# Expert layer of a two-layer decoder: up projection with the weights as the stationary operand

**Profile.** How to read it: one execution, slowest core, us unless ns; L and a number is a source line. 1 busy time by engine, 2 the same in 40 slices (tenths; PEclk the granted TensorE clock), 3 DMA queues, 4 the chain that set the end, 5 groups by cost and what they waited for, 6 DMA issues and landing times.

```text
span 2270.3 us, 63482 instructions
## 1 busy us (share of the span) xinstructions
PE 1769.9 (78%) x20877; PEld 1366.0 (60%) x20877; DVE 1396.5 (62%) x3671; ACT 1242.9 (55%) x4126; POOL 1606.0 (71%) x2248
## 2 busy tenths in 40 slices
PE   4888888899996668788887999988000599999990
PEld 3777777688885545555555788865000366666660
DVE  3666666588887956666665788877300244444446
ACT  3777777466666866666664677755111244444440
POOL 7999998577775766667663666646488677777771
PEclk9999999999999979999998899995555799999995
DMA  9400000000000035555553000010011111111117
GB/s 326 102 2 2 2 2 6 12 18 18 18 17 2 1 95 167 160 168 168 169 162 114 17 19 19 20 44 1 30 51 51 43 43 44 44 43 44 44 39 229
DMA packets 114555, 145.19 MB, mean 64 GB/s; under 512 B 14337, under 2 KB 90690, under 8 KB 113474
## 3 DMA queue, kind: packets, MB, share of 16 engines
q1 hardware_dynamic: 105794, 123.56, 18.6%
q0 software_dynamic: 8448, 17.58, 2.3%
HBM read 76.55 MB, written 64.54 MB: 62 GB/s over the span
## 4 chain that ended last, share of the span: by engine, by line
PE 48%; POOL 23%; DMA 12%; DVE 9%; issue 5%; ACT 2%; SPq 1%; POOLq 0%; DVEq 0%; ACTq 0%
POOL root L544 11%; PE bank L1093 10%; PE bank L1253 7%; PE bank L1239 6%; POOL sorted_rows L572 5%; DMA arena<-pos_dram 5%; PE bank L1108 5%; DMA pos_dram<-arena 5%; PE bank L1196 4%; PE bank L1155 3%; DVE arena L993 3%; PE bank L1100 3%; POOL rstd L518 2%; PE bank L1271 2%; PE bank L1137 2%
## 5 line engine op out<-in xcount | busy, mean ns | idle before, releaser
L700 ACT ACTIVATE arena<-bank 128x512 f32<-128x512 f32 x384 | 230.5, 600 | 203.0 <-PE bank L1239 202.9
L1253 PE MATMUL bank<-v,arena 128*64 128x64 f32 x8192 | 303.4, 229 | 0.0
L1253 PEld LDWEIGHTS bank<-v,arena 128*64 128x64 f32 x8192 | 267.6, 141 | 40.4 <-issue 32.6
L1239 PE MATMUL bank<-w_sb,arena 128*128 128x128 f32 x1536 | 246.3, 284 | 22.0 <-POOL arena L538 17.1
L544 POOL TENSOR_TENSOR root<-ss,half 128x20 f32<-128x20 f32 x64 | 262.4, 4100 | 0.0
L1093 PE MATMUL bank<-w_sb,xn 128*128 x544 | 257.2, 595 | 0.0
L585 POOL TENSOR_TENSOR arena<-arena 128x512 f32<-128x512 f32 x136 | 171.1, 1258 | 89.4 <-ACT arena L748 88.3
L876 DVE TENSOR_TENSOR arena<-bank,b_sb 128x512 f32<-128x512 f32 x136 | 94.1, 692 | 219.1 <-PE bank L1093 219.1
L670 ACT COPY v<-bank 64x64 f32<-64x64 f32 x1024 | 216.7, 212 | 20.1
L1239 PEld LDWEIGHTS bank<-w_sb,arena 128*128 128x128 f32 x1536 | 166.7, 142 | 98.0 <-POOL arena L538 42.4
L748 ACT ACTIVATE arena<-arena 128x512 f32<-128x512 f32 x136 | 85.8, 631 | 255.1 <-DVE arena L876 255.1
(11 more groups left out here) (178 smaller groups left out, 4603.1 us busy)
## 6 DMA issues: line engine op xcount, KB each, us to landing
pos_dram<-arena SPq DMA_DIRECT2D x64, 512.0 KB, 4.0
arena<-pos_dram SPq DMA_DIRECT2D x128, 256.0 KB, 3.8
sorted_rows<-arena SPq DMA_DIRECT2D x4, 2244.0 KB, 27.4
arena<-sorted_rows SPq DMA_DIRECT2D x136, 66.0 KB, 1.8
ctx_sb<-in_ctx_in SPq DMA_DIRECT2D x128, 64.0 KB, 1.8
arena<-y_tok SPq DMA_DIRECT2D x32, 256.0 KB, 4.1
w_sb<-in_w SPq DMA_DIRECT2D x3, 2048.0 KB, 13.6
out<-x_sb SPq DMA_DIRECT2D x16, 256.0 KB, 3.3
```

The source lines that it names most:

```text
L700: act.activation(pT[:, k % 2, half * HALF:(half + 1) * HALF], bank[:, 7, :], ACT.Exp, scale=SCALE).then_inc(s["pT_out"], 1)
L1239: mm = pe.transpose(bank[:, 7, g % (PAIRS // 2) * P:(g % (PAIRS // 2) + 1) * P], probs[:, k % 2, g * P:(g + 1) * P], ident)
L1253: mm = pe.matmul(half_rows(pv_ps, b)[:, g * PVW:g * PVW + PVN], pT[:, k % 2, g * P + b * S:g * P + (b + 1) * S], v2[:, k, b * PVB + g * PV ...
```

**Old kernel.**

| | before |
|---|---|
| median of 3 runs | 2271.91 us (2269.77 to 2276.89) |
| profiled execution | 2272.52 us |
| its span | 2270.3 us |
| TensorE busy (matmul / weight load) | 1769.9 us (78%) / 1366.0 us (60%) |
| VectorE, ScalarE, GpSimd busy | 1396.5, 1242.9, 1606.0 us |
| up (L1093) | 544 instructions, 257.2 us busy |
| hidden transposition (L1100) | 544 instructions, 81.8 us busy |
| down (L1108) | 1088 instructions, 143.7 us busy |
| multiplication by the gate (L585, GpSimd) | 136 instructions, 171.1 us busy |

**Task.**

```python
E, D, DFF = (8, 128, 512)
logits = xt @ Wr + br
pr, idx = jax.lax.top_k(logits, 2)
w = jax.nn.softmax(pr, axis=-1)
...
for e in range(W1.shape[0]):
    h = jax.nn.silu(xt @ W1[e] + b1[e]) * (xt @ W2[e] + b2[e])
    y = y + (h @ W3[e] + b3[e]) * cw[:, e:e + 1]
```

**Change tried.** The first weights become the stationary operand of `up` and the transposed rows the moving one, so that the hidden values come out with the inner units on the partitions, as `down` needs them. The weights of the tile's expert, both matrices beside each other, are first copied by ScalarE from the resident array to a ring of two buffers. The transposition of the hidden values and its copy go; the lags of `down` and `store` shrink by one. The biases become per-partition columns that VectorE reads with a broadcast. The multiplication by the gate moves from GpSimd to VectorE.

```diff
-    dict(ln=0, xn=2, f1=3, lg=4, load=0, row=2, up=3, hid=5, down=6, store=7), before="e"),
+    dict(ln=0, xn=2, f1=3, lg=4, load=0, row=2, up=3, down=5, store=6), before="e"),
...
-        hT = arena[:, 12 * HK:13 * HK].rearrange("p (n k) -> p n k", n=2)
-        hid = arena[:, 13 * HK:14 * HK].rearrange("p (n k) -> p n k", n=2)
+        hid = arena[:, 12 * HK:14 * HK].rearrange("p (n k) -> p n k", n=SLOTS)
+        w_now = arena[:, 8 * HK:10 * HK].rearrange("p (n m f) -> p n m f", n=2, m=2)
...
-    pipeline(pool, [(gated_hidden, L["up"]), (spread_y, L["store"])], etiles)
+    pool.wait_ge(s["held_out"], tiles)
+    pipeline(pool, [(spread_y, L["store"])], etiles)
...
+    def weights_in(t, k, q):
+        act.reg_load(expert, expert_of[0:1, bass.ds(t, 1)])
+        at = bass.ds(act.snap(expert, min_val=0, max_val=E - 1) * (2 * DFF), 2 * DFF)
+        at_least(act, s["up"], t - 1)
+        act.copy(w_now[:, k % 2, :, :].rearrange("p n f -> p (n f)"), w12_sb[:, at]).then_inc(s["weights"], 1)
...
-    pipeline(act, [(rows_T_out, L["row"]), (hid_T_out, L["hid"]), (silu, L["up"])], etiles)
+    pipeline(act, [(rows_T_out, L["row"]), (weights_in, L["row"]), (silu, L["up"])], etiles)
...
     def biases(t, k, q):
-        dve.tensor_tensor(gates[:, k % 2, :], bank[:, 1 + 2 * (k % 2), :], b1_sb[:, at], ALU.add).then_inc(s["gate_in"], 1)
-        at_least(dve, s["hid_xpose"], t - 1)
-        dve.tensor_tensor(hid[:, k % 2, :], bank[:, 2 + 2 * (k % 2), :], b2_sb[:, at], ALU.add).then_inc(s["hidden_in"], 1)
+        dve.tensor_tensor(gates[:, k % 2, :].rearrange("p (c i) -> p c i", c=CH), bank[:, 1 + 2 * (k % 2), :].rearrange("p (c i) -> p c i", c=CH),
+                          b12_sb[:, bass.ds(first, CH)].unsqueeze(2).broadcast_to([P, CH, P]), ALU.add).then_inc(s["gate_in"], 1)
+        at_least(dve, s["down"], t - 3)
+        dve.tensor_tensor(hid[:, k, :].rearrange("p (c i) -> p c i", c=CH), bank[:, 2 + 2 * (k % 2), :].rearrange("p (c i) -> p c i", c=CH),
+                          b12_sb[:, bass.ds(first + E * CH, CH)].unsqueeze(2).broadcast_to([P, CH, P]), ALU.add).then_inc(s["hidden_in"], 1)
+
+    def gated_hidden(t, k, q):
+        dve.wait_ge(s["gate"], t + 1)
+        dve.wait_ge(s["hidden_in"], t + 1)
+        dve.tensor_tensor(hid[:, k, :], hid[:, k, :], gates[:, k % 2, :], ALU.mult).then_inc(s["hidden"], 1)
...
-    pipeline(dve, [(biases, L["up"]), (y_out, L["down"]), (expert_in, L["row"])], etiles)
+    pipeline(dve, [(biases, L["up"]), (y_out, L["down"]), (expert_in, L["row"]), (gated_hidden, L["up"])], etiles)
...
     def up(t, k, q):
         pe.wait_ge(s["row_T"], t + 1)
+        pe.wait_ge(s["weights"], t + 1)
         at_least(pe, s["hidden_in"], t - 1)
-        for n, wt in enumerate((w1_sb, w2_sb)):
-            mm = pe.matmul(bank[:, 1 + 2 * (k % 2) + n, :], rows_T[:, k, :], wt[:, at], start=True, stop=True)
+        for n in range(2):
+            for c in range(CH):
+                mm = pe.matmul(bank[:, 1 + 2 * (k % 2) + n, c * P:(c + 1) * P], w_now[:, k % 2, n, c * P:(c + 1) * P], rows_T[:, k, :], start=True, stop=True)
         mm.then_inc(s["up"], 1)
-
-    def hid_xpose(t, k, q):
-        pe.wait_ge(s["hidden"], t + 1)
-        at_least(pe, s["hid_T"], t)
-        for c in range(CH):
-            mm = pe.transpose(bank[:, 5, c * P:(c + 1) * P], hid[:, k % 2, c * P:(c + 1) * P], ident)
-        mm.then_inc(s["hid_xpose"], 1)
...
-    pipeline(pe, [(row_xpose, L["row"]), (hid_xpose, L["hid"]), (up, L["up"]), (down, L["down"]), (expert_in, L["row"])], etiles)
+    pipeline(pe, [(row_xpose, L["row"]), (up, L["up"]), (down, L["down"]), (expert_in, L["row"])], etiles)
```

More of the change, by code:

```diff
@@ L111, with build @@
 POS_SIGNALS = ["pos", "pos_out", "biased_scores", "pos_set", "qv"]
-def build(nc, x, ctx_in, mask, wpack, wqk, cols, headmask, order_no, rope, pos_e, neg_tri_t, neg_tri, before, etile_order, w1, w2, w3, b1,
-          b2, b3, wr, br, dest, out):
+def build(nc, x, ctx_in, mask, wpack, wqk, cols, headmask, order_no, rope, pos_e, neg_tri_t, neg_tri, before, etile_order, w1, w2, w3, b12,
+          b3, wr, br, dest, out):
     tiles = x.shape[0] // P
@@ L129, in build @@
         "m": Sublayer("m", LN_SIGNALS + ["kept", "held_out", "held_y", "logits", "logits_out", "route", "second", "counted", "placed", "row_out", "row_dest",
-                                         "row_xpose", "row_T", "up", "gate_in", "hidden_in", "gate", "hidden", "hid_xpose", "hid_T", "down",
+                                         "row_xpose", "row_T", "weights", "up", "gate_in", "hidden_in", "gate", "hidden", "down",
                                          "y", "y_dest", "first_added", "mixed"],
-                      dict(ln=0, xn=2, f1=3, lg=4, load=0, row=2, up=3, hid=5, down=6, store=7), before="e"),
+                      dict(ln=0, xn=2, f1=3, lg=4, load=0, row=2, up=3, down=5, store=6), before="e"),
     }
@@ L158, in build @@
         eps = sb("eps", [P, 1 + H + KV])
-        w1_sb = sb("w1_sb", [P, E * DFF])
-        w2_sb = sb("w2_sb", [P, E * DFF])
+        w12_sb = sb("w12_sb", [P, E * 2 * DFF])
         w3_sb = sb("w3_sb", [P, E * CH * P])
-        b1_sb = sb("b1_sb", [P, E * DFF])
+        b12_sb = sb("b12_sb", [P, 2 * E * CH])
         b3_sb = sb("b3_sb", [P, E * P])
@@ L248, in build @@
         zero_rows = sb("zero_rows", [P, P])
-        b2_sb = arena[:, 8 * HK:8 * HK + E * DFF]
-        hT = arena[:, 12 * HK:13 * HK].rearrange("p (n k) -> p n k", n=2)
-        hid = arena[:, 13 * HK:14 * HK].rearrange("p (n k) -> p n k", n=2)
+        hid = arena[:, 12 * HK:14 * HK].rearrange("p (n k) -> p n k", n=SLOTS)
+        w_now = arena[:, 8 * HK:10 * HK].rearrange("p (n m f) -> p n m f", n=2, m=2)
         gates = arena[:, 5 * HK:6 * HK].rearrange("p (n k) -> p n k", n=2)
@@ L309, in build @@
         moe_in = sem("moe_in")
-        b2_in = sem("b2_in")
         rows_zero = sem("rows_zero")
@@ L358, in _ @@
             assert len(small) == SMALL_LOADS
-            for to, of in ((w1_sb[:, :], w1), (w2_sb[:, :], w2), (w3_sb[:, :], w3), (b1_sb[:, :], b1)):
+            for to, of in ((w12_sb[:, :].rearrange("p (e n f) -> p n e f", e=E, n=2)[:, n, :, :], wt.rearrange("p (e f) -> p e f", e=E)) for n, wt in enumerate((w1, w2))):
+                sp.dma_start(to, of).then_inc(moe_in, 16)
+            for to, of in ( (w3_sb[:, :], w3), (b12_sb[:, :], b12)):
                 sp.dma_start(to, of).then_inc(moe_in, 16)
@@ L403, in _ @@
             sp.wait_ge(resid_sem(moe), 4 * tiles)
-            sp.dma_start(b2_sb, b2).then_inc(b2_in, 16)
             def load_rows(t, k, q):
@@ L580, in spread_y @@
                     pool.indirect_dma_start(y_tok, bass.IndirectOffsetOnAxis(ap=y_to[:, n:n + 1], axis=0), y_sb[:, k, :], None).then_inc(y_st[k], 16)
[L582 to L585, removed]
                 if name == "a":
@@ L748, in silu @@
                     act.activation(gates[:, k % 2, :], gates[:, k % 2, :], ACT.Silu).then_inc(s["gate"], 1)
[L750 to L753, removed]
                 if name == "c":
@@ L763, in _ @@
                     pipeline(act, [(row_out, 0)], tiles)
-                    pipeline(act, [(rows_T_out, L["row"]), (hid_T_out, L["hid"]), (silu, L["up"])], etiles)
+                    expert = act.alloc_register("act_expert")
+                    act.wait_ge(moe_in, 16 * 4)
+                    pipeline(act, [(rows_T_out, L["row"]), (weights_in, L["row"]), (silu, L["up"])], etiles)
                     continue
@@ L872, in biases @@
             def biases(t, k, q):
-                at = bass.ds(dve.snap(expert[k], min_val=0, max_val=E - 1) * DFF, DFF)
+                first = dve.snap(expert[k], min_val=0, max_val=E - 1) * CH
                 dve.wait_ge(s["up"], t + 1)
                 at_least(dve, s["hidden"], t - 1)
-                dve.tensor_tensor(gates[:, k % 2, :], bank[:, 1 + 2 * (k % 2), :], b1_sb[:, at], ALU.add).then_inc(s["gate_in"], 1)
-                at_least(dve, s["hid_xpose"], t - 1)
-                dve.tensor_tensor(hid[:, k % 2, :], bank[:, 2 + 2 * (k % 2), :], b2_sb[:, at], ALU.add).then_inc(s["hidden_in"], 1)
+                dve.tensor_tensor(gates[:, k % 2, :].rearrange("p (c i) -> p c i", c=CH), bank[:, 1 + 2 * (k % 2), :].rearrange("p (c i) -> p c i", c=CH),
[7 more added lines that the diff above has]
+                dve.tensor_tensor(hid[:, k, :], hid[:, k, :], gates[:, k % 2, :], ALU.mult).then_inc(s["hidden"], 1)
             def y_out(t, k, q):
@@ L898, in experts_vector @@
             dve.wait_ge(moe_in, 16 * 4)
-            dve.wait_ge(b2_in, 16)
             dve.wait_ge(s["placed"], 1)
@@ L1088, in up @@
             def up(t, k, q):
-                at = bass.ds(pe.snap(expert[k], min_val=0, max_val=E - 1) * DFF, DFF)
                 pe.wait_ge(s["row_T"], t + 1)
+                pe.wait_ge(s["weights"], t + 1)
                 at_least(pe, s["hidden_in"], t - 1)
-                for n, wt in enumerate((w1_sb, w2_sb)):
```

(16 more changed lines are left out.)

**Estimate beforehand.** The prediction took TensorE's queue to bound the expert stage: 1.78 + 0.89 + 0.11 = 2.78 us per tile, 0.38 us less, or 51 us over 136 tiles. With 1 us left for new waits it gave 2222 us, range 2213 to 2239 us.

**After the run.** Faster: a run takes 2.3% less time than it did.

| | before | after |
|---|---|---|
| median of 4 runs | 2272.59 us (2269.77 to 2276.89) | 2220.56 us (2218.86 to 2222.07) |
| ratio of after to before, 95% interval | | 0.9768 [0.9753, 0.9783] |
| span of the profiled execution | 2270.3 us | 2219.2 us |
| from the first up to the load of the results | 438.59 us | 387.73 us |
| from there to the end | 46.09 us | 46.31 us |

The kernel became 52.0 us faster. The spans differ by 51.1 us, and the expert stage, from the start of the first up projection (at 1785.62 us before, 1785.16 us after) to the load of the results (2224.21 and 2172.89 us), holds 50.9 us of that. What lies ahead of it and behind it moved by less than half a microsecond each.

A forecast was written before the change was run, and what follows sets the result against it.

The forecast's parts named there:

- TensorE as the limit: Expert stage: TensorE sets the pace, busy 100.00 of 100 us, with a period of 3.16 us between up projections.
- Up in 16 instructions: Up on TensorE: 16 instructions of 128 columns at down's 0.111 us each take 1.78 us, 0.06 us more.
- The feared case: Expert stage on TensorE: 24 weight loads per tile not hidden, period 6.75 us, about 2760 us; chance of slower 0.04.
- The sum: TensorE's new period per expert tile: 1.78 + 0.89 + 0.11 = 2.78 us, 0.38 us less; 51 us over 136 tiles.
- the weights' copy hidden: Expert stage: the weights are copied a step ahead, so their copy should be hidden.
- waits that newly show at the start of the stage: Start of the expert stage: an allowance of 1 us for newly showing waits.
- The other engines: Expert stage: others must fit 2.78 us; ScalarE at most 1.85 us, VectorE 2.80 us, GpSimd loses 1.26 of 2.43 us.
- The upper end of the range: Expert stage: 2239 us, allowing for a 2.90 us period set by VectorE or the chain through ScalarE.
- GpSimd was to fall by the whole product: GpSimd in the expert stage: it loses the multiplication by the gate, 1.26 of its 2.43 us per tile.

**Why the prediction was right.**

The prediction gave 2222 us (2213 to 2239 us); the kernel took 2220.56 us against 2272.59 us before, a ratio of 0.9768 [0.9753, 0.9783].

**The main cause.** In the expert stage TensorE's queue sets the period of each of the 136 tiles, and the change takes the four transpositions of the hidden values, 0.44 us of 3.16 us, out of it. With the transposition and its copy alone taken out of the kernel before, up and the product in their old form, the kernel took 2203.66 us beside 2263.43 us for the kernel before on the same chip: 59.8 us less, which is 136 times 0.44 us. The whole change gave less, 52.0 us, since up in its new form costs 0.07 us per tile more: the period is 2.79 us in place of 2.72 us.

**TensorE as the limit.** That TensorE was busy for 100 of 100 us is not enough by itself, since the ends of its matmuls are modelled. The prediction took the price of each step from the starts of successive groups, and the runs bear this out on both sides of the change: with the transposition's 0.44 us taken out of the kernel before, the period went from 3.16 to 2.72 us; with half of down, 0.45 us, taken out of the kernel after, it went from 2.79 to 2.38 us on average and the time to 2157.18 us.

**Up in 16 instructions.** The step was that 128-column instructions with a weight load each go at the pace of down, 0.111 us, and so cost 1.78 us in place of 1.72 us, 0.06 us more. Up now takes 1.79 us of the queue, 0.112 us an instruction, while its 16 weight loads last 1.87 us in all and run beside the matmuls. Down showed that in the kernel before already: the same form, eight times in a row. The feared case, in which the loads no longer hide and each load with its matmul takes 0.27 us, did not come. The Trainium skill, in TensorE: Matmul & The Clock Gate, Step-by-step: what each phase is for, says that the engine may pull a weight load ahead of matmuls in flight, so that the next weights load while the present ones are used; the trace agrees, with 0.112 us from matmul to matmul.

**The sum.** Forecast were 1.78 + 0.89 + 0.11 = 2.78 us; measured are 1.79 + 0.90 + 0.10 = 2.79 us. From the first up projection to the load of the results the stage went from 438.59 to 387.73 us, 50.9 us less, where 51 us were forecast. That 51 is 136 times 0.38 us put too low: the product is 51.7 us. The slip of 0.7 us is small beside the range. The prediction had the weights' copy hidden and set aside 1 us for waits that newly show at the start of the stage. Up waited for the copy for 1.0 us in all, 0.95 us of it ahead of the first up, where it was set aside. The stage as measured starts behind that wait, and what stands ahead of it did not grow: the first row transposition began earlier, at 1782.82 us in place of 1784.49 us, and so the first up began at 1785.16 us in place of 1785.62 us. That offset was luck; why the rows came earlier was not tested.

**The other engines.** They were to fit into the period, and do. ScalarE was put at 1.85 us per tile at most and takes 62.85% of 2.79 us, 1.75 us; its copy of 1024 columns lasts 1.05 us, not 1.18 us. VectorE was bounded by GpSimd's price of the product, which gave 2.80 us; on VectorE the product lasts 0.69 us and not 1.26 us, and the engine is busy for 79.63% of 2.79 us, 2.22 us. The upper end of the range allowed for a period of 2.90 us set by VectorE or by the chain through ScalarE; neither came near. With half of down left out the same kernel ran at 2.38 us per tile, so the limits of both lie no higher than that.

**What missed.** GpSimd was to fall by the whole product, 1.26 of 2.43 us, to 1.17 us per tile. It fell to 57.14% of 2.79 us, 1.59 us. Most of the missing 0.42 us is the one-column operation ahead of each scatter, whose median length went from 0.185 to 0.62 us; it is held up by the product on VectorE, as the last section shows. GpSimd was not on the path, so the time does not show it, but the step as it was put, that an engine which loses an instruction loses just its length, failed.

**The product on VectorE brought no time.** Moved alone in the kernel before, it gave 2264.32 us beside 2263.43 us, ratio 0.9999 [0.9984, 1.0014]; put back on GpSimd in the kernel after, it gave a ratio of 0.9782 [0.9757, 0.9808] against 0.9768 for the full change. In that kernel GpSimd was busy for 87 us in 100 us, so the move is room for later work and no gain now. The room is real: with half of down left out the period was 2.38 us, less than the 2.43 us per tile for which GpSimd was busy when it had the product.

**What to carry to other kernels.**

Where one engine's queue has no gap, price a change by the starts of successive groups in that queue, and look in the same trace for a group that already has the form that the change brings in: here the eight instructions of down gave the price of the sixteen of up to within 0.01 us. Choosing which operand is stationary so that the result comes out in the layout that the next product needs saves a transposition on TensorE, here at the price of a copy on an engine with room. To see which part of such a change pays, take the suspected cost alone out of the old kernel: taking out the transposition and its copy accounted for all of the gain, and the rest of the change gave some of it back.

**What the runs showed of the hardware.**

GpSimd's one-column operation, which reads and writes a single column in SBUF, lasts 0.18 us alone. When it starts after VectorE's product has started, it ends just behind it. The timeline of the kernel after, first a pair in which GpSimd came first, then one in which VectorE did:

```profile
2002.09 0.18 POOL L562 TENSOR_TENSOR held<-half 128x1 f32<-128x1 f32 x1 [1.02 <-DVE o_sb L888]
2002.10 0.71 DVE L882 TENSOR_TENSOR arena<-arena 128x512 f32<-128x512 f32 x1
...
2004.76 0.68 DVE L882 TENSOR_TENSOR arena<-arena 128x512 f32<-128x512 f32 x1
2004.88 0.62 POOL L562 TENSOR_TENSOR held<-half 128x1 f32<-128x1 f32 x1 [1.20 <-DVE o_sb L888]
```

In the second pair it starts at 2004.88 us, 0.12 us after the product, and both end within 0.06 us of each other, at 2005.44 and 2005.50 us. So it goes in 108 of the 136 tiles: the operation ends 0.04 to 0.06 us after the product. In the other 28 it lasts 0.18 to 0.19 us; 20 of these start within 0.01 us of the product's start, as in the first pair, 6 start 0.16 to 0.36 us ahead of it, and 2 when no product runs. That the product on VectorE is the reason, and not the new form of the biases or the weight copy, is shown by the experiments (the line of the operation; least, median and greatest length in ns). The kernel after, then the kernel after with the product put back on GpSimd, then the kernel before with the product alone moved to VectorE:

```profile
L562 POOL TENSOR_TENSOR held<-half x136: 182/621/742, 1795.8 to 2170.2; 128x1 f32<-128x1 f32 x136
```

```profile
L562 POOL TENSOR_TENSOR held<-half x136: 182/187/207, 1791.6 to 2163.8; 128x1 f32<-128x1 f32 x136
```

```profile
L564 POOL TENSOR_TENSOR held<-half x136: 182/618/708, 1792.9 to 2214.8; 128x1 f32<-128x1 f32 x136
```

The Trainium skill, in SBUF — State Buffer, Who interferes with whom, says that a VectorE instruction with two inputs in SBUF contends with a GpSimd instruction that reads SBUF. The product has two such inputs, and the trace agrees: 621 and 618 ns with it on VectorE, 187 ns without. Here it cost no time that the runs show: GpSimd still waited for 136.6 us for VectorE's result of down, and with the product back on GpSimd the ratio was 0.9782 against 0.9768.
